# Adapter B times K and P times the expert factor over packed high and low halves, with quantisation groups merged outwards through four rotating tiles

**Trace summary.** How to read it: one execution, slowest core, us unless ns; L and a number is a source line. 1 busy time by engine, 2 the same in 40 slices (tenths; PEclk the granted TensorE clock), 3 DMA queues, 4 the chain that set the end, 5 groups by cost and what they waited for, 6 DMA issues and landing times.

```text
span 476.1 us, 5627 instructions
## 1 busy us (share of the span) xinstructions
PE 461.1 (97%) x2182; PEld 352.9 (74%) x2182; DVE 392.2 (82%) x381; ACT 358.1 (75%) x299; POOL 5.6 (1%) x11
## 2 busy tenths in 40 slices
PE   8899989999999899999999999999999999989896
PEld 8537878888688777777777777787778768857774
DVE  1376889897999989996999799999989995999600
ACT  1499977893799986579789959968989778968002
POOL 0000010000000000000000000000000000000000
PEclk9999999999999999999999999999999999999999
DMA  8998323302143222605035106304304104101102
GB/s 270 362 361 339 75 64 136 99 12 67 43 164 124 89 45 88 200 0 156 11 134 154 56 1 187 112 1 155 144 8 149 55 1 132 56 1 44 45 0 89
DMA packets 35836, 50.35 MB, mean 106 GB/s; under 512 B 26626, under 2 KB 26882, under 8 KB 33538
## 3 DMA queue, kind: packets, MB, share of 16 engines
q1 hardware_dynamic: 34802, 42.66, 27.9%
q0 software_dynamic: 1008, 7.34, 4.1%
HBM read 39.51 MB, written 10.49 MB: 105 GB/s over the span
## 4 chain that ended last, share of the span: by engine, by line
PE 73%; DVE 14%; issue 4%; ACT 4%; DMA 3%; SPq 1%; DVEq 0%; ACTq 0%
PE bank L971 11%; PE bank L973 10%; PE bank L972 10%; DVE val L626 7%; PE bank L854 5%; PE bank L948 5%; PE bank L880 5%; PE bank L919 4%; PE bank L923 4%; PE bank L920 4%; PE bank L902 4%; DMA kst<-k_in 3%; PE bank L811 3%; DVE inside L619 3%; DVE val L609 2%
## 5 line engine op out<-in xcount | busy, mean ns | idle before, releaser
L417 ACT ACTIVATE val<-level,shift,small 128x2048 f32<-128x2048 int16 x64 | 133.9, 2093 | 16.2 <-DVE val L626 16.1
L626 DVE COPY_PREDICATED val<-inside,val 128x2048 f32<-128x2048 uint8 x56 | 142.8, 2550 | 0.3
L406 ACT ACTIVATE level<-xq,inv 128x2048 int16<-128x2048 f32 x64 | 127.9, 1999 | 0.8
L971 PE MATMUL bank<-p_hi,x_hi 128*128 128x512 f32 x256 | 101.8, 398 | 0.0
L973 PE MATMUL bank<-p_hi,x_lo 128*128 128x512 f32 x256 | 100.0, 391 | 0.0
L972 PE MATMUL bank<-p_lo,x_hi 128*128 128x512 f32 x256 | 99.9, 390 | 0.0
L609 DVE TENSOR_SCALAR val<-val,width,unshift 128x2048 f32<-128x2048 f32 x64 | 87.3, 1366 | 13.9 <-ACT val L417 13.5
L619 DVE TENSOR_SCALAR inside<-absx,thr 128x2048 uint8<-128x2048 f32 x56 | 72.1, 1300 | 3.9 <-ACT absx L396 3.9
L971 PEld LDWEIGHTS bank<-p_hi,x_hi 128*128 128x128 f32 x256 | 48.1, 188 | 17.0 <-issue 8.4
L973 PEld LDWEIGHTS bank<-p_hi,x_lo 128*128 128x128 f32 x256 | 48.1, 188 | 10.4
L972 PEld LDWEIGHTS bank<-p_lo,x_hi 128*128 128x128 f32 x256 | 48.1, 188 | 10.1 <-issue 0.2
(11 more groups left out here) (91 smaller groups left out, 459.8 us busy)
## 6 DMA issues: line engine op xcount, KB each, us to landing
xs<-xt_in SPq DMA_DIRECT2D x8, 1024.0 KB, 4.9
out_t<-ost SPq DMA_DIRECT2D x16, 512.0 KB, 3.0
wst<-w_in SPq DMA_DIRECT2D x14, 512.0 KB, 3.5
xq<-xt_in POOLq DMA_DIRECT2D x7, 1024.0 KB, 6.1
la<-la_in SPq DMA_DIRECT2D x4, 512.0 KB, 5.3
lb<-lb_in SPq DMA_DIRECT2D x4, 512.0 KB, 12.7
kst<-k_in SPq DMA_DIRECT2D x4, 512.0 KB, 16.1
kst<-k_in SPq DMA_DIRECT2D x1, 2048.0 KB, 9.0
```

The source lines that it names most:

```text
L406: nc.scalar.activation(level[:, g % 2], xq[:, c % 2], ACT.Copy, scale=inv[:, g:g + 1]).then_inc(levels_made, 1)
L417: nc.scalar.activation(val[:, turn(c, g)], level[:, g % 2], ACT.Relu, bias=shift[:, g:g + 1], scale=par[:, 1, g:g + 1]).then_inc(raised, 1)
L626: nc.vector.copy_predicated(val[:, acc(c)], inside[:, g % 2], val[:, turn(c, g)]).then_inc(merged, 1)
L971: mm(o, x_hi[:, s, k, at], p_hi[:, h, k], start=False, stop=False)
```

**Old kernel.**

| what | before |
|---|---|
| median of three runs | 481.31 us (480.68 to 481.42) |
| the profiled execution: its own time, its span | 477.87 us, 476.1 us |
| PE busy | 461.1 us, 97% |
| DVE busy | 392.2 us, 82% |
| ACT busy | 358.1 us, 75% |
| granted TensorE clock | full in all 40 slices |
| chain that ended last | PE 73%, DVE 14%, issue 4%, ACT 4%, DMA 3% |

**Computes.**

```python
# x: (8, 256, 1024); 8 thresholds, deltas and zero points; E=4 experts of rank 16; adapters of rank 32
def cond(x, thresholds, deltas, zero_points):          # quantisation, 8 groups by |x|
    gi = sum(abs(x)[..., None] <= thresholds, -1)
    idx = minimum(gi, 7); d = deltas[idx]; zp = zero_points[idx]
    q = (clip(round(x / d) + zp, 0, 63) - zp) * d
    return where(gi == 8, 0, q)
def ffn0(xq, router_w, A, B):                          # top 2 of 4 experts
    gates = softmax(top2(xq @ router_w.T))
    return einsum('te,teo->to', gates, einsum('ter,eor->teo', einsum('tf,erf->ter', xq, A), B) * 4)
def cond1(x, label, W, lA, lB):                        # base plus one of five adapters
    return x @ W.T + (x @ lA[label]) @ lB.T * 0.5
def ffn1(x, gate, kernel, bias, A, B, As, Bs):         # base plus mixed and shared adapters
    return x @ kernel + bias + (x @ A_eff.T) @ B_eff.T + (x @ As.T) @ Bs.T
x = x + ffn0(cond(x, ...), ...)
x = x + ffn1(cond1(x, ...), ...)
```

**Modification.** V and the expert factor were made as follows: V from full-precision fp32 operands, the expert factor from three fp32r products per tile of P. Both now have a packed weight tile, the low part in one half of the columns and the high part in the other (V has a third block of 32 columns, of which only the first two blocks of the result are read), and two products per tile, with the high and the low part of K' or P. The two halves of the result are then added: ACT copies one half, DVE adds the other, ACT copies the sum to the second slot of `tb`. V's products move from before step 0 and after step 7 to after steps 1 and 10. The groups are taken in reverse order, the zeroing (`begin`) comes with the first of them in place of the last, and the mask turns from "at most" to "above"; `val`'s four tiles rotate through all roles in place of two fixed pairs. DVE's ordering of the experts is issued with fewer waits between its steps. Some loads change order, and `TAKEN` moves groups between the first 18 slots (21 there before, 20 after).

```diff
     ident_raw, _ = place("ident_raw", [P, P], F32, zt_at)
     tst, _ = place("tst", [P, 2, D], F32, tb_at)
     warm, _ = place("warm", [P, WARM], F32, tb_at)
-    bw, bw_at = place("bw", [P, KT, P], F32)
-    bu, _ = place("bu", [P, 2, 2 * R], F32, bw_at)
+    bw, _ = place("bw", [P, KT, P], F32, xs_at, 2 * w_bytes)
+    bwp, _ = place("bwp", [P, KT * 2 * R + R], F32R)
+    bwp_k = bwp[:, 0:KT * 2 * R].rearrange("p (k c) -> p k c", k=KT)
+    bu, _ = place("bu", [P, 2, 2 * R], F32)
     cbd, _ = place("cbd", [P, BATCH // BG, P], F32, zt_at, TOK * 4)
     bdmask, _ = place("bdmask", [P, P], F32, zt_at, P * 4)
-    bet_hi, _ = place("bet_hi", [P, KT, 2 * ER], F32R, ost_at)
-    bet_lo, _ = place("bet_lo", [P, KT, 2 * ER], F32R, ost_at, KT * 2 * ER * 4)
+    betp, _ = place("betp", [P, KT, 2 * ER], F32R, ost_at)
     assert arena[0] <= nc.sbuf_usable_end, (arena[0], nc.sbuf_usable_end)
     t_dram = nc.dram_tensor("t_dram", (R, BATCH, D), F32).ap()
     u_dram = nc.dram_tensor("u_dram", (BATCH, P, KT, R), F32).ap()
...
-    LAGS = [(2, 3, 4, 5, 6)] * 2 + [(2, 4, 5, 6, 7)] * (BATCH - 4) + [(1, 2, 3, 4, 5)] * 2
-    TAKEN = [2, 0, 2, 1, 1, 2, 1, 1, 1, 1, 1, 1, 1, 1, 1, 2, 1, 1]
+    LAGS = [(2, 3, 3, 4, 5, 6)] * 2 + [(2, 4, 4, 5, 6, 7)] * (BATCH - 4) + [(1, 2, 2, 3, 4, 5)] * 2
+    TAKEN = [0, 1, 1, 2, 2, 1, 2, 1, 1, 1, 1, 1, 1, 1, 1, 1, 1, 1]
     ORDER = [(c, g) for c in range(BATCH) for g in range(G)]
...
 
+    HOMES = [[0, 1, 2, 3]]
+    for c in range(1, BATCH):
+        first, second, third, fourth = HOMES[-1]
+        HOMES.append([third, fourth, second, first])
+
     def acc(c):
 
-        return c % 2
+        return HOMES[c][0]
 
     def turn(c, g):
 
-        return acc(c) if g == 0 else 2 + g % 2
+        return HOMES[c][0 if g == 0 else 1 + (g - 1) % 3]
+
+    def group(g):
+
+        return slice(G - 1 - g, G - g)
 
     x_v, w_v, k_v = a["xt"], a["w"], a["k"]
     KO = KT // KPARTS
...
             for i in range(KPARTS):
                 sp.dma_start(kst[:, i * KO:(i + 1) * KO], k_v[0, :, i * KO:(i + 1) * KO]).then_inc(k_part_in[i], 16)
             sp.dma_start(wst[0], w_v[0]).then_inc(w_in[0], 16)
+            sp.wait_ge(itok_in, 16)
+            label = [sp.value_load(itok_sb[0:1, b:b + 1], min_val=0, max_val=LAB - 1) for b in range(BATCH)]
...
+                             a["alt"][bass.ds(label[b], 1)].rearrange("o r i -> (o r) i")).then_inc(alt_in, 16)
+            sp.dma_start(wst[1], w_v[1]).then_inc(w_in[1], 16)
             sp.dma_start(xq[:, 0], x_v[0]).then_inc(x_first_in, 16)
-            sp.dma_start(ident_raw, a["ident"]).then_inc(ident_in, 16)
...
+                if g == 3 and c:
+                    act.wait_ge(mid_made, c)
+                elif g >= 4:
+                    act.wait_ge(merged, c * (G - 1) + g - 3)
+                elif c and g < 3:
                     act.wait_ge(merged, c * (G - 1) + g - 2)
-                elif c and g:
-                    act.wait_ge(merged, c * (G - 1) + 1 - g)
-                nc.scalar.activation(val[:, turn(c, g)], level[:, g % 2], ACT.Relu, bias=shift[:, g:g + 1],
-                                     scale=par[:, 1, g:g + 1]).then_inc(raised, 1)
+                nc.scalar.activation(val[:, turn(c, g)], level[:, g % 2], ACT.Relu, bias=shift[:, group(g)],
...
                         act.wait_ge(ofull, KT)
+                        act.wait_ge(vfull, 1)
                     nc.scalar.activation(kp_hi[:, o], kst[:, o], ACT.Copy).then_inc(kp_hi_made, 1)
 
-            def v_rows(h):
+            def v_lo_rows(h):
+
                 act.wait_ge(vfull, h + 1)
                 for g in range(2):
                     act.wait_ge(t_stored[g], 16)
-                for s in range(2):
-                    last = nc.scalar.activation(tb[R:2 * R, s, h * HALF:(h + 1) * HALF], misc[3 * R:4 * R], ACT.Copy, scale=LORA1)
-                last.then_inc(v_made, 1)
+                nc.scalar.activation(tb[R:2 * R, 0, h * HALF:(h + 1) * HALF], vbank[h][0:R], ACT.Copy, scale=LORA1).then_inc(v_lo_made, 1)
+
+            def v_copy():
+                act.wait_ge(v_made, HALVES)
+                nc.scalar.activation(tb[R:2 * R, 1], tb[R:2 * R, 0], ACT.Copy).then_inc(v_copied, 1)
+
+            def bwp_hi():
+                act.wait_ge(bw_in, 16)
+                nc.scalar.activation(bwp_k[:, :, R:2 * R], bw[:, :, 0:R], ACT.Copy).then_inc(bwp_hi_made, 1)
 
             def gate_exp(c):
...
 
-            def bp_out(s):
+            def bp_lo_out():
 
                 for h in range(HALVES):
                     act.wait_ge(bpfull, h + 1)
                     for g in range(2, NG):
                         act.wait_ge(t_stored[g], 16)
-                    nc.scalar.activation(tb[2 * R:P, s, h * HALF:(h + 1) * HALF], sbank[h][ER:2 * ER], ACT.Copy).then_inc(bp_made, 1)
+                    nc.scalar.activation(tb[2 * R:P, 0, h * HALF:(h + 1) * HALF], sbank[h][0:ER], ACT.Copy).then_inc(bp_lo_made, 1)
+
+            def bp_copy():
+                act.wait_ge(bp_made, HALVES)
+                nc.scalar.activation(tb[2 * R:P, 1], tb[2 * R:P, 0], ACT.Copy).then_inc(bp_copied, 1)
 
             def bias_hi():
                 act.wait_ge(bias_in, 16)
...
             act.wait_ge(ident_in, 16)
             nc.scalar.activation(ident, ident_raw, ACT.Copy).then_inc(ident_made, 1)
+            def u_out(n):
+                act.wait_ge(ufull, n + 1)
+                if n >= 2:
+                    act.wait_ge(u_stored[n % 2], 16 * (n // 2))
+                nc.scalar.activation(ust[:, n % 2], ubank, ACT.Copy).then_inc(u_made, 1)
+
             act.wait_ge(tables, 1)
+            u_out(0)
+            act.wait_ge(cfull, 1)
+            act.wait_ge(bwp_made, 1)
+            weight_hi(1)
             levels(0, 0)
             raise_levels(0, 0)
-            v_rows(0)
             magnitude(0)
             levels(0, 1)
             raise_levels(0, 1)
-            weight_hi(1)
             levels(0, 2)
             def p_out(n):
                 act.wait_ge(ofull, n + 1)
...
+                    v_lo_rows(V_AT.index(n - 1))
+                if n - 3 == V_AT[1]:
+                    v_copy()
                 if n == STEPS - 1:
                     act.wait_ge(ofull, STEPS - 1)
                     act.wait_ge(bet_in, 16)
...
                 v = val[:, turn(c, g)]
-                nc.vector.tensor_scalar(v, v, width[:, g:g + 1], unshift[:, g:g + 1], ALU.min, ALU.add).then_inc(valued, 1)
+                nc.vector.tensor_scalar(v, v, width[:, group(g)], unshift[:, group(g)], ALU.min, ALU.add).then_inc(valued, 1)
 
             def mask(c, g):
 
                 if g == 1:
-                    dve.wait_ge(abs_made, c + 1)
                     if c:
                         dve.wait_ge(merged, c * (G - 1))
                 elif g >= 3:
                     dve.wait_ge(merged, c * (G - 1) + g - 2)
-                nc.vector.tensor_scalar(inside[:, g % 2], absx, thr[:, g - 1:g], None, ALU.is_le).then_inc(masked, 1)
+                nc.vector.tensor_scalar(inside[:, g % 2], absx, thr[:, group(g)], None, ALU.is_gt).then_inc(masked, 1)
 
             def merge(c, g):
                 dve.wait_ge(valued, c * G + g + 1)
                 dve.wait_ge(masked, c * (G - 1) + g)
-                if g >= 2:
+                if g == 1:
+                    dve.wait_ge(begun, c + 1)
+                else:
                     dve.wait_ge(merged, c * (G - 1) + g - 1)
                 nc.vector.copy_predicated(val[:, acc(c)], inside[:, g % 2], val[:, turn(c, g)]).then_inc(merged, 1)
 
-            def finish(c):
-
-                dve.wait_ge(merged, (c + 1) * (G - 1))
-                nc.vector.scalar_tensor_tensor(val[:, acc(c)], absx, thr[:, G - 1:G], val[:, acc(c)],
-                                               ALU.is_gt, ALU.mult).then_inc(q_made, 1)
+            def begin(c):
+
+                dve.wait_ge(valued, c * G + 1)
+                dve.wait_ge(abs_made, c + 1)
+                nc.vector.scalar_tensor_tensor(val[:, acc(c)], absx, thr[:, group(0)], val[:, acc(c)],
+                                               ALU.is_gt, ALU.mult).then_inc(begun, 1)
 
             def quant(c, g):
                 value(c, g)
-                if g == 1:
-                    mask(c, 1)
-                if g and g + 1 < G:
+                if g == 0:
+                    begin(c)
+                if g + 1 < G:
                     mask(c, g + 1)
                 if g:
                     merge(c, g)
-                if g + 1 == G:
-                    finish(c)
 
             def weight_lo(m):
                 n = step_of(m)
...
                     dve.wait_ge(ofull, n - 1)
                 nc.vector.tensor_tensor(w_lo[side(n)], wst[side(n)], w_hi[side(n)].bitcast(F32), ALU.subtract).then_inc(w_lo_made, 1)
+
+            def v_add(h):
+                dve.wait_ge(v_lo_made, h + 1)
+                row = tb[R:2 * R, 0, h * HALF:(h + 1) * HALF]
```

(134 more changed lines are left out.)

23 lines of the change are left out of this document (11 added, 12 removed).

**Effect.** The kernel now needs 2.5% less time.

| | before | after |
|---|---|---|
| median | 481.37 us (480.68 to 482.91, 4 runs) | 469.58 us (468.19 to 470.41, 4 runs) |
| profiled execution, span | 477.87 us, 476.1 us | 469.77 us, 468.0 us |
| mean granted clock in it | 1.000 | 0.989 |

The ratio is 0.9751, with a 95% interval of 0.9714 to 0.9787: 11.8 us faster. The profiled execution of before had TensorE's full clock throughout; of seven others of the same kernel, timed later on one chip, one at a mean clock of 1.000 took 477.71 us and six at 0.989 to 0.993 took 481.21 to 483.51 us. So 8.1 us of the gain can be seen between the two traces, and the other 3.7 us go with the lower clock in ordinary executions of before.

The account below looks back on a forecast made before the run. PE was taken to bound the kernel, busy 461.1 of 476.1 us, with DVE close behind. From 481.3 us, less 10.6 (V 7.0, expert factor 3.6), less 1.8, plus 1.0, came about 470; predicted 470.0 us, range 466.0 to 475.0.

Parts of the forecast that it names:

- The expert factor saves 3.6 us: In the expert factor, fp32r products drop from 48 to 32, taking 3.6 us of in-line work from PE.
- V (adapter B times K') saves 3.5 us twice, 7.0 in all, nearly all on the path: In the first stage, each V falls from 7.13 us to 3.63 us on PE; 7.0 us saved in all.
- PE will stand about 1.5 us ahead of step 0, for the low part of W: At step 0, without V ahead of it, PE waits about 1.5 us for the first low part of W.
- The wait of 1.56 us at step 2 goes: At step 2 of the first stage, the new spread of groups should remove PE's wait of 1.56 us.
- The last mid gains 1.8 us: Before the last mid product, the 2.35 us zeroing moves into 5.22 us in which DVE waited; counted as 1.8 us.
- DVE can be 12 us earlier, at a cost of 1 us, with 3 us of work more: DVE gains some 3 us of additions, must be 12 us earlier using its waits; 1 us is given back.
- The base: The starting time of the sum, 481.3 us, from which the savings were subtracted.

**Why the prediction was right in its sum and wrong in a step.**

The forecast was 470.0 us, and 469.6 us was measured. Between the medians the main cause is the new order of the quantisation groups: they come in reverse, the zeroing of a batch moves from its last group to its first, and |x| is made one group earlier. This alone, in the kernel before, gave 475.1 us where before took 482.8 us on that chip, 7.7 us less. Put back in the changed kernel, with the zeroing last and |x| one group later, it left 480.0 us in place of 469.6. The second cause is that the expert factor has sixteen products less: with a third product per tile put back the kernel took 473.1 us, 3.5 us more. Between the two traces, of which the one of before ran at full clock, the shares are the other way round: 4.9 us in the expert factor's stretch and 3.9 us between the last two mids (mid is PE's first product from a quantised batch, for which the batch's last operation on DVE must be done). The order gains more between medians than between traces, and that difference goes with the clock.

- *The expert factor saves 3.6 us.* Right: 3.63 us between the windows of that stretch with and without the third product. The whole stretch fell from 12.22 to 7.34 us, as the waits in it went too.
- *V (adapter B times K') saves 3.5 us twice, 7.0 in all, nearly all on the path.* This is the step that failed. PE's products did shrink, but the first stage (the 16 steps that make P), which holds both products of V, ended at 178.70 us against 178.64, though waits of PE for the low part of W (3.1 us in two) went there as well. The fp32 products had run in front of the stage's step 0 and of its step 8, where PE would have waited in any case: at step 0 for the loads of `alt` (the adapter rows of the eight batches), which before landed at about 37 us by an estimate from their issue, when V's product ended, and at step 8 for DVE's split of K', which began at 123.55 us before and at 123.53 us after. Moved away, V left waits of 3.66 and 3.69 us and a clock of 0.72 behind both, worth another 1.75 us at the first (5.37 less 3.62 us) and about 2.1 us at the second. The packed products were then paid in full elsewhere: the pass of either half made twice cost 3.5 us. Work can be hidden where it was and open where it goes.
- *PE will stand about 1.5 us ahead of step 0, for the low part of W.* The place was right, the size and the releaser were not: it stood 3.66 us for the DMA of `alt`. The wait that was foreseen lay behind that one: where PE waited for `alt` only at the products that read it, it stood 1.71 us for the low part of W. The wait at step 8 was not in the forecast at all. *The wait of 1.56 us at step 2 goes.* It went.
- *The last mid gains 1.8 us.* The mechanism was right, the size too small: 3.9 us between the last two mids (45.29 to 41.43), 3.2 with the order alone. Beside the wait of 1.83 us at mid, 1.26 us ahead of a closing product went.
- *DVE can be 12 us earlier, at a cost of 1 us, with 3 us of work more.* DVE's busy time rose by 0.5 us only, 392.2 to 392.7. In the second stage it kept pace: no wait of PE for DVE is left there. In the first stage it could not give more: with both new waits cut down PE was 8 us ahead at step 9 and 0.7 us ahead at the end of the stage, DVE busy 56.67 of 59 us, and the time was 469.8 us.
- *The base.* The sum began at the median of 481.3 us, but its rows came from an execution of 477.9 us at full clock. The missing 3.4 us go with a mean clock of 0.989 to 0.993 in most ordinary executions. The traces show 8.1 us, the medians 11.8.

So the sum met the measured time by luck as much as by its mechanism. Of its 11.4 us, 7.0 were V's and did not come. In their place came 2.1 us more at the last mid, 1.3 us of waits in the expert factor's stretch, the 1 us given back for DVE, and 3.7 us that go with the clock, less 0.7 us lost in the two stages.

Where the ordinary executions of before lose their clock is not shown, since the trace of before is of one that lost none. The likeliest place is the last mid: with the zeroing and |x| as before in the changed kernel, PE stood 3.52 us there, the clock was 0.51 in the next 10 us and the rest took 34.27 us instead of 29.38; and the kernel before with the new order, which has no wait there, ran at 0.993 to 1.000. Three of its four executions were below full clock all the same, so that is not the only place, and all of it remains argued. So does the share of the four rotating tiles, of the ordering with fewer waits and of the new spread of groups, which were not run alone. From the order alone (475.1) to the whole change (469.6) 5.5 us remain, of which 3.5 are the expert factor; the medians of before that belong to these two differ by 1.5 us, so the remainder is no surer than that.

**What to carry to other kernels.**

Before counting a shortened product as gain, ask what its engine would wait for in its place: long work in front of a wait is a filler, and a cheaper one moved elsewhere can cost as much. An operation that reads a shared tile last holds up the next batch's writer; moving it to the front of the batch, with what it lets start earlier, can be worth more than its own length: here 2.35 us against 3.1 us between traces and 7.7 us between medians. Begin a sum and take its rows from the same execution, and look at the granted clock of both.

**What the runs showed of the hardware.**

A wait of PE can cost more than its length: behind 3.66 and 3.69 us the clock was 0.72 over 6 and 10 us, behind 3.52 us it was 0.51 over 10 us. It isn't a matter of length alone. With the pass of V's second half made twice, a wait of 2.79 us was followed by a clock of 0.72 as well (first two rows below), and with PE's waits at steps 0 and 8 cut down a later one of 2.02 us was, over 4 us. A wait of 2.94 us in the kernel before with the new order of groups was not (last two rows).

```profile
32.58 5.41 PE L954 MATMUL bank<-aefft,wst 128*128 128x256 f32 x16 [2.79 <-DMA alt<-alt_in]
...
34.00:40.00 6.00, 6.00 (x24) 4.95 (x22) 1.98 (x4) 1.47 (x3) 0.00 (x0) 0.72 1.05 416
```

```profile
178.89 0.50 PE L940 MATMUL bank<-p_hi,bet_hi 128*128 128x512 f32 x1 [2.94 <-DVE bet_lo L764]
...
178.00:184.00 6.00, 5.11 (x22) 4.24 (x23) 6.00 (x5) 1.68 (x2) 0.00 (x0) 1.00 0.35 149
```

The executions of one kernel differ in step with the mean clock: before took 477.71 us at a mean clock of 1.000 and 483.51 us at 0.989 on one chip.
